# Writing two probability slots to DRAM in one transfer, and reading the blocks back one slot later

## What was changed

The two slots of a unit are written by one transfer of 512 KB once the second is turned, so `written` counts 16 for a unit instead of 32. In the queue's list the reads of unit u, which stood behind the write of slot 2u + 2, stand behind the write of unit u + 1.

```diff
         def wait_written(eng, u):
 
-            eng.wait_ge(written[u % (PR // 2)], 32 * (u // (PR // 2) + 1))
+            eng.wait_ge(written[u % (PR // 2)], 16 * (u // (PR // 2) + 1))
...
-            def write(n):
-
-                sp.wait_ge(turned, n + 1)
-                u = n // 2
-                sp.dma_start(blocks[u % DR, n % 2, :, :], probs[:, n % PR, :, :, :].rearrange("p j x q -> p (j x q)"))\
+            def write(u):
+
+                sp.wait_ge(turned, 2 * u + 2)
+                at = 2 * u % PR
+                sp.dma_start(blocks[u % DR, :, :, :].rearrange("s p y -> p s y"),
+                             probs[:, at:at + 2, :, :, :].rearrange("p s j x q -> p s (j x q)"))\
                   .then_inc(written[u % (PR // 2)], 16)
...
             for n in range(FIRST, NS + 4):
                 if n < EARLY:
                     loads(n)
-                if 0 <= n - TLAG - 1 < NS - ENDING:
-                    write(n - TLAG - 1)
-                if (n - TLAG - 1) % 2 == 0 and 0 < n - TLAG - 1 <= NS - ENDING:
+                if (n - TLAG) % 2 == 0 and 0 <= n - TLAG - 2 < NS - ENDING:
+                    write((n - TLAG) // 2 - 1)
+                if (n - TLAG - 1) % 2 == 1 and 2 < n - TLAG - 1 <= NS - ENDING + 1:
                     cross((n - TLAG - 1) // 2 - 1)
                 if n >= EARLY:
                     loads(n)
```

## What the kernel has to compute

```python
q, k, v = x @ Wq, ctx @ Wk, ctx @ Wv              # split into 16 heads of 64
logits = einsum('bhqd,bhkd->bhqk', q, k) * 64**-0.5 + col_bias
x = einsum('bhqk,bhkd->bhqd', softmax(logits), v).merge_heads() @ Wo + bo + x
```

## Baseline

| | |
|---|---|
| median of 3 runs | 762.66 us (761.58 to 764.44) |
| profiled execution, its own time | 763.27 us |
| its span in the trace | 761.5 us |
| busy, share of the span: TensorE, ScalarE, VectorE, GpSimd | 95%, 82%, 73%, 47% |
| the chain that ended last: DMA `blocks<-probs`, SyncE's issue of the reads (L413), DMA `probsT<-blocks` | 10%, 5%, 3% |
| SyncE's queue at L413 waiting for `blocks<-probs`, 360 to 680 us | 116.4 us in 62 waits |
| the same, 100 to 350 us | 2.1 us in 3 waits |
| SyncE's queue at L402 waiting for VectorE's turn, 100 to 350 us | 127.0 us in 63 waits |
| DMA, share of 16 engines by the queue of the kernel; rate over the span | 61.8%; 193 GB/s |
| issue to landing, median: `blocks<-probs`, `probsT<-blocks` | 2.8 us, 2.7 us |

### Its profile

How to read it: one execution, slowest core, us unless ns; L and a number is a source line. 1 busy time by engine, 2 the same in 40 slices (tenths; PEclk the granted TensorE clock), 3 DMA queues, 4 the chain that set the end, 5 groups by cost and what they waited for, 6 DMA issues and landing times.

```text
span 761.5 us, 19274 instructions
## 1 busy us (share of the span) xinstructions
PE 719.7 (95%) x5805; PEld 570.1 (75%) x5805; DVE 555.2 (73%) x2563; ACT 620.9 (82%) x2572; POOL 354.7 (47%) x428
## 2 busy tenths in 40 slices
PE   6999999999999999999999998889998999799997
PEld 5777787778777787877777776767776777587775
DVE  6475676766766766767988888777979697767664
ACT  4896887878887877778998989887989798777774
POOL 5562543434663333535464848554555444423332
PEclk8999999999999999999999999999999999999999
DMA  6376665655776545445666776767666666665554
GB/s 216 102 225 205 209 200 169 184 171 163 231 214 201 177 153 177 155 159 178 220 215 219 225 216 212 235 192 226 219 197 222 211 206 208 212 216 172 164 162 131
DMA packets 182919, 147.88 MB, mean 194 GB/s; under 512 B 13632, under 2 KB 145824, under 8 KB 182816
## 3 DMA queue, kind: packets, MB, share of 16 engines
q1 hardware_dynamic: 182160, 146.59, 61.8%
q10 hardware_dynamic: 656, 0.06, 0.1%
HBM read 79.48 MB, written 67.11 MB: 193 GB/s over the span
## 4 chain that ended last, share of the span: by engine, by line
PE 61%; DMA 14%; DVE 12%; SPq 6%; issue 4%; ACT 4%; POOL 0%; ACTq 0%
PE ps_p L512 11%; PE ps_p L514 10%; PE ps_p L513 10%; DMA blocks<-probs 10%; PE ps_o L662 10%; PE ps_s L621 9%; SPq L413 5%; PE ps_y L512 4%; ACT probs L832 3%; DVE probs L1006 3%; DMA probsT<-blocks 3%; PE ps_y L514 2%; PE ps_y L513 2%; DVE nmax L995 2%; DVE o_hl L1017 1%
## 5 line engine op out<-in xcount | busy, mean ns | idle before, releaser
L832 ACT ACTIVATE probs<-ps_s,nmax 128x128 f32<-128x128 f32 x1024 | 368.0, 395 | 114.1 <-DVE nmax L989 94.8
L468 POOL TENSOR_TENSOR probs<-probs,rden 128x512 f32<-128x512 f32 x252 | 262.4, 1041 | 378.0 <-DVE rden L1000 376.7
L989 DVE CUSTOM_DVE_ANT_0 ps_s<-ps_s,bias 128x128 f32<-128x128 f32 x768 | 199.8, 323 | 113.0 <-issue 113.0
L832 ACT ACTIVATION_READ_ACCUMULATOR probs<-ps_s,nmax 128x1 f32 x1024 | 236.8, 234 | 0.0
L1006 DVE STREAM_TRANSPOSE probs<-probs 128x512 f32<-128x512 f32 x252 | 174.3, 692 | 0.7 <-POOL probs L468 0.7
L662 PE MATMUL ps_o<-probsT,v_sb 128*64 128x128 f32 x1504 | 102.8, 279 | 18.8 <-DMA probsT<-blocks 14.4
L621 PEld LDWEIGHTS ps_s<-k_sb,q_sb 64*128 64x128 f32 x1536 | 93.2, 187 | 35.0 <-ACT probs L832 20.7
L621 PE MATMUL ps_s<-k_sb,q_sb 64*128 64x128 f32 x1536 | 111.6, 285 | 1.1 <-ACT probs L832 0.8
L989 DVE DVE_READ_ACCUMULATOR2_ANT nmax<- 128x1 f32 x768 | 109.1, 142 | 0.0
L662 PEld LDWEIGHTS ps_o<-probsT,v_sb 128*64 128x64 f32 x1504 | 80.6, 136 | 37.0 <-DMA probsT<-blocks 20.4
L512 PE MATMUL ps_p<-c_hl,w_hl 128*128 128x512 f32 x192 | 78.7, 410 | 6.3 <-DVE nk L939 6.0
(11 more groups left out here) (123 smaller groups left out, 1144.9 us busy)
## 6 DMA issues: line engine op xcount, KB each, us to landing
blocks<-probs SPq DMA_DIRECT2D x252, 256.0 KB, 2.8
probsT<-blocks SPq DMA_DIRECT2D x504, 128.0 KB, 2.7
raw<-in_raws SPq DMA_DIRECT2D x29, 256.0 KB, 3.8
raw<-in_raws SPq DMA_DIRECT2D x24, 192.0 KB, 3.7
xT<-in_x SPq DMA_DIRECT2D x4, 256.0 KB, 4.5
out_x<-xT SPq DMA_DIRECT2D x4, 256.0 KB, 3.4
v_sb<-in_rows ACTq DMA_DIRECT2D x1, 49.5 KB, 2.9
tok_i<-in_tokens ACTq DMA_DIRECT2D x1, 1.5 KB, 2.6
```

Source lines behind the costliest of these rows:

```text
L468: pool.tensor_tensor(p, p, rden[:, n % 4, :].unsqueeze(1).unsqueeze(3).to_broadcast([P, NB32, 4, BL]), ALU.mult).then_inc(norm_done, 1)
L832: last = act.activation(dst, src, ACT.Exp, scale=scale, bias=nmax[:, n % 4, j:j + 1], accum_out=den[:, n % 4, j:j + 1])
L989: last = dve.tensor_tensor_reduce(sc, sc, bias[:, layer, :], 1.0, FAR, ALU.add, ALU.min, nmax[:, n % 4, j:j + 1])
```

## Forecast, written ahead of the run

In the mixed part the prediction took SyncE's queue, with a DRAM write's landing in each lap, to set the pace. Sum: 762.7 - 13 + 2 = 751.7 us; predicted 752 us, range 743 to 763.

## Timing with the edit

About level: a run takes 0.42% less time than it did.

The changed kernel takes 760.28 us (757.07 to 764.82, 20 runs) where the kernel before took 763.29 us (759.82 to 765.40, 20 runs) in the same comparison: ratio 0.9958, 95% interval 0.9944 to 0.9972. It is faster by 0.4%, against the 1.4% that was forecast. The profiled execution took 761.24 us, its span is 759.5 us.

A forecast was written before the change was run, and what follows sets the result against it.

The forecast's parts named there:

- The lag of the queue: SyncE's queue, 360 to 680 us: each lap holds a write's landing, 5 to 6 us; under 3 us after the change.
- Most of the 16.6 us should go, I count 13 us: Mixed wide and narrow slots, 360 to 680 us: of TensorE's 12.7 + 3.9 us waiting for probsT, 13 us are won.
- 2 us lost at the start and at the end: First units and the end: reads start about a slot later without the wide part's reserve, costing 2 us.
- The reserve of the wide part: Wide part: later reads land at 214.0 us, their weighing comes at 216.3, leaving 2 us to spare.
- the strongest way to the other side: Purely wide parts: loads or larger writes eat the reserve, some 60 units wait 0.3 us each, about 770 us; slower: 0.11.

## Review

### Why the prediction was right in direction and wrong in size

The forecast was 752 us, from 13 us won where wide and narrow slots are mixed and 2 us lost at the start and the end; 760.28 us were measured, 0.4% less than before. A weighing is TensorE's product of a unit's probabilities in `probsT` with the values, counted from 0 in order of time.

The main cause of the measured 0.4%: moving a unit's reads behind the next unit's write ends the lag of SyncE's queue, which is worth 8.7 us in the mixed part, and makes the same reads late at four weighings at the start, at the first mixed units and at the end, which costs 5.0 us. 5.0 - 8.7 = -3.7 us; by the ratio the kernel gained 3.2 us. The agreement is no closer than one pair of traces allows: 1.5 of the 5.0 us are a slow stretch of TensorE's clock, and another of 1.6 us, which also came in kernels without the new order in the mixed part, is left out.

**The lag of the queue** was read rightly. It was said that each lap of the queue holds the landing of a write, and that a unit between the write and its reads would hide it. The queue's waits for landings between 360 and 680 us went from 116.4 us to none, and TensorE's waits for `probsT` there from 16.6 us to none. With the order alone changed, and two writes kept, the ratio was 0.9972 (0.9952 to 0.9991), like the whole change's 0.9958 (0.9944 to 0.9972); with the larger write alone it was 1.0388. The Trainium skill (DMA: Bandwidth & Descriptors, Rules for kernel authors) advises, for overlap with compute, to issue a DMA early, do compute, and wait on its semaphore late. The traces agree, with another unit's write in the place of the compute: between 360 and 680 us the queue waits 166.1 us for the 512 KB writes to land with the reads directly behind them, and not at all with a unit between. The advice of the same table of the Trainium skill, to coalesce many small transfers into one large transfer, gained nothing that could be told apart here, for transfers of 256 KB.

**"Most of the 16.6 us should go, I count 13 us"** is the step that failed: the term was 8.7 us. The sum took each of the sixteen waits that the profile puts down to reads as if the reads alone held TensorE. Seven of these weighings have a second releaser and still wait after, without any read, and the sum can be read off: 1.54, 0.78, 0.79, 0.78, 0.70, 0.79 and 2.97 us, together 8.35 us; 16.6 - 8.35 = 8.25 us, which is nearly the measured 8.7. At all seven the wait ends 0.10 to 0.15 us after VectorE has emptied the single PSUM bank `ps_o`, which the weighing needs as well. The longest of the waits put down to the reads, 2.97 us, was as long without them. At three of the seven (1.52, 0.77 and 2.97 us) the trace of the kernel before shows already that the bank came free 0.10 us before the weighing, at two of them later than the reads: 5.3 of the 16.6 us could have been taken off before the change was made. The releaser that the profile names is one of several; the other decides what taking it away is worth. With TensorE's waits for reads taken out and the queue left lagging, the time was that of before (0.9997, 0.9974 to 1.0020): ScalarE's waits for writes went from 2.9 to 13.8 us, and at one weighing the `ps_o` bank came late for that reason and held TensorE as long as the reads had. A somewhat lower mean clock (0.990 against 0.992) may have had a part in that time. It was the lag that had to go, not the wait that showed it.

**"2 us lost at the start and at the end"** was the second term too small: it is 0.70 us at the start, 1.09 us at weighing 48, and 1.69 us at the end with 1.47 us more for matmuls that ran at a granted clock of 0.75 to 0.82 behind that wait. This last share is not sure to recur: with the reads moved and two writes kept, the weighing waited 2.1 us for its reads at the same place and the granted clock behind it stayed at 1.00. The start too varies between traces: where no read was late there, weighing 0 came at 40.46 us in one kernel and at 41.45 us in another. Weighing 48 was not looked at: there the first mixed slots let two weighings follow each other in 4.1 us (346.82 to 350.88) instead of 6.43, and the reserve of 2 us was gone. Two runs bear it out: with the reads of these four units put ahead again in the changed kernel the ratio to the kernel before was 0.9920 (0.9889 to 0.9950), and with only these four moved behind in the kernel before 1.0074 (1.0039 to 1.0108), though in the profiled execution of the latter 3.9 us of the time lost lie in the mixed part, for a reason that stays open.

**The reserve of the wide part**, put at 2 us, held. From weighing 4 to 47 the two kernels differ by a constant 0.70 us, and no wait for `probsT` appears. By the trace the reads there landed 2.6 us before their weighing (median; the least was 0.8 us), where it had been 6.0 us in the kernel before. So the strongest way to the other side, a few tenths at each of some 60 wide units, didn't happen.

### What to carry to other kernels

A queue that issues in program order pays a landing in every lap when a read stands directly behind the write it needs; put another unit's write between them, and check the units at the edges, where work comes closer together than in the steady part: they can keep the early order. Before a wait is counted as a gain, look up which other semaphores the same instruction waits for and when their releasers ended; what lies behind the second of them is all that can be won at that wait. Taking away the wait in which a lag shows can move it to another engine, here from TensorE's reads to ScalarE's writes.

### What was not expected of the hardware

- Reads that went out right behind a 512 KB write landed later: median 3.4 us from issue to landing against 2.8 us with two writes of 256 KB in the same order (and 2.7 us before); with the reads behind a 512 KB write that had landed it was 2.6 us. The issue of four reads right behind the large write took about 2.4 us where it had been 1.8.
- A 512 KB write landed in 3.2 us, a 256 KB one in 2.5 to 2.8 us (medians of kernels with two writes): twice the bytes added 0.4 to 0.7 us. The Trainium skill (Perfetto Trace Analysis, DMA Instruction — HWDGE) says that the semaphore of a write to HBM can come surprisingly late, as the write must be confirmed first. This fits, but no run here takes the confirmation apart from the rest.
- The same idle 2.97 us of TensorE before weighing 110 was followed by a granted clock of 1.00 in the trace of the kernel before and of 0.59 in that of the changed kernel, and of 0.57 behind 3.21 us in a kernel with the old order in the mixed part. With the larger write alone an idle stretch of 3.61 us at the same place was spared as well. Why these two were spared stays open.
